# Unread constant products on TensorE before the first stage's value product and between the last tiles' products

### Which function is being tuned?

```python
# block 1, on layernorm(x)
attn = (q + k + v) / 3.0           # each _lin_lora(x, dequantised W, A, B)
x1 = x + _lin_lora(attn, Wo, A3, B3)
d = _lin_lora(silu(g) * u, Wd, A_down, B_down)
return x1 + d
# block 2: correlation of layernorm(x) with ctx by FFT, top 8 lags, softmax, weighted sum of shifted ctx
# block 3, on layernorm(x)
logits = jnp.einsum('bsd,ed->bse', x, route_w)
topk_v, topk_idx = jax.lax.top_k(logits, 1)
h = jnp.einsum('bsd,erd->bser', x, A)
out = jnp.einsum('bser,eor->bso', one_hot(topk_idx) * topk_v * h, Bw)
```

### What was edited?

`pe_mt_keep_warm` adds two float32 products of 128x128 by 128x512 into a PSUM bank that nobody reads them from, behind the transposes of input tiles 0 and 1 and ahead of `pe_mt(4)`. `pe_keep_warm` adds one product of the same size: ahead of `pe_turn_wh` of tiles 14 and 15, and behind `pe_turn_h` of tile 15. None of them waits on a semaphore or raises one.

```diff
+    def pe_mt_keep_warm(pe):
+
+        for _ in range(2):
+            nc.tensor.matmul(ps[:, 7], w3[:, 0, 0:P], w3[:, 1], start=True, stop=True)
...
+    def pe_keep_warm(pe):
+
+        nc.tensor.matmul(ps[:, KW], spec[:, INV], eb[:], start=True, stop=True)
...
             x_turn(pe, 0)
             x_turn(pe, 1)
+            pe_mt_keep_warm(pe)
             pe_mt(pe, 4)
...
             def piece(at):
                 if a := at(0, 4):
                     pe_q(pe, *a[:2])
+                if (a := at(5)) and a[0] >= TT - 2:
+                    pe_keep_warm(pe)
                 if a := at(5):
                     pe_turn_wh(pe, *a[:2])
...
                 if a := at(4):
                     pe_turn_h(pe, *a[:2])
+                if (a := at(4)) and a[0] == TT - 1:
+                    pe_keep_warm(pe)
```

### What did one profiled run look like?

How to read it: one execution, slowest core, us unless ns; L and a number is a source line. 1 busy time by engine, 2 the same in 40 slices (tenths; PEclk the granted TensorE clock), 3 DMA queues, 4 the chain that set the end, 5 groups by cost and what they waited for, 6 DMA issues and landing times.

```text
span 805.0 us, 10361 instructions
## 1 busy us (share of the span) xinstructions
PE 750.9 (93%) x3256; PEld 532.1 (66%) x3256; DVE 567.3 (70%) x1291; ACT 420.6 (52%) x759; POOL 242.2 (30%) x196
## 2 busy tenths in 40 slices
PE   3879999999999999999999999999999789989975
PEld 1335778777888888888888888887776334434433
DVE  5989774567897477557738656662446999999983
ACT  7794753655664264344445525531224666757651
POOL 0001221033363333243334243331121342344441
PEclk9999999999999999999999999999999998999997
DMA  7464210012323013103202201101333544626301
GB/s 223 135 246 144 69 53 1 1 40 66 109 88 106 14 50 120 40 20 99 79 26 79 89 30 39 66 29 46 80 90 86 118 132 138 169 87 173 97 27 40
DMA packets 31287, 67.27 MB, mean 84 GB/s; under 512 B 4801, under 2 KB 5185, under 8 KB 31233
## 3 DMA queue, kind: packets, MB, share of 16 engines
q1 hardware_dynamic: 31232, 66.60, 27.6%
HBM read 45.61 MB, written 4.19 MB: 62 GB/s over the span
## 4 chain that ended last, share of the span: by engine, by line
PE 68%; issue 13%; DVE 8%; POOL 7%; ACT 2%; DMA 1%; SPq 0%; POOLq 0%; DVEq 0%; ACTq 0%
PE ps L674 20%; PE ps L676 19%; PE ps L675 19%; POOL pn L1127 4%; PE ps L645 3%; POOL en L1076 2%; POOL pw L857 1%; DMA lb<-in_lora_attn_b 1%; PE ps L464 1%; PE ps L463 1%; PE ps L700 1%; PE ps L905 1%; DVE stats L535 1%; DVE piece_c L390 1%; PE ps L1215 1%
## 5 line engine op out<-in xcount | busy, mean ns | idle before, releaser
L674 PE MATMUL ps<-x_hi,w_hi 128*128 128x512 f32 x448 | 176.3, 393 | 0.2
L676 PE MATMUL ps<-x_hi,w_lo 128*128 128x512 f32 x448 | 174.7, 390 | 0.0
L675 PE MATMUL ps<-x_lo,w_hi 128*128 128x512 f32 x448 | 174.4, 389 | 0.0
L790 POOL TENSOR_TENSOR h_lo<-hf,h_hi 128x512 fp32r<-128x512 f32 x56 | 74.0, 1321 | 246.5 <-ACT h_hi L785 246.4
L799 DVE TENSOR_TENSOR acc<-acc,ps 128x512 f32<-128x512 f32 x112 | 76.4, 685 | 77.1 <-PE ps L676 77.1
L674 PEld LDWEIGHTS ps<-x_hi,w_hi 128*128 128x128 f32 x448 | 84.1, 188 | 21.7 <-issue 4.1
L778 DVE TENSOR_TENSOR hf<-hf,ps 128x512 f32<-128x512 f32 x56 | 38.4, 686 | 84.1 <-PE ps L676 84.1
L525 POOL TENSOR_TENSOR w_lo<-wt,w_hi 128x512 fp32r<-128x512 f32 x42 | 62.4, 1486 | 113.8 <-ACT w_hi L518 113.8
L676 PEld LDWEIGHTS ps<-x_hi,w_lo 128*128 128x128 f32 x448 | 84.1, 188 | 17.9
L675 PEld LDWEIGHTS ps<-x_lo,w_hi 128*128 128x128 f32 x448 | 84.2, 188 | 17.3
L772 ACT ACTIVATE hf<-ps 128x512 f32<-128x512 f32 x56 | 33.5, 598 | 107.6 <-PE ps L676 107.5
(11 more groups left out here) (153 smaller groups left out, 1326.5 us busy)
## 6 DMA issues: line engine op xcount, KB each, us to landing
codes_sb<-in_codes SPq DMA_DIRECT2D x40, 256.0 KB, 3.0
scale_sb<-in_scale_rows SPq DMA_DIRECT2D x80, 128.0 KB, 2.9
kc<-ku SPq DMA_DIRECT2D x64, 128.0 KB, 3.2
kx<-ku SPq DMA_DIRECT2D x32, 256.0 KB, 3.7
lft<-in_lora_ft SPq DMA_DIRECT2D x14, 512.0 KB, 4.4
acc<-in_x SPq DMA_DIRECT2D x4, 1024.0 KB, 7.7
ctx<-in_ctx SPq DMA_DIRECT2D x16, 256.0 KB, 4.2
out<-fin SPq DMA_DIRECT2D x16, 256.0 KB, 2.6
```

What stands on the lines that cost most here:

```text
L674: nc.tensor.matmul(bank, hi, rhs_hi, start=start, stop=False)
L675: nc.tensor.matmul(bank, hi, rhs_lo, start=False, stop=False)
L676: return nc.tensor.matmul(bank, lo, rhs_hi, start=False, stop=stop)
L790: nc.gpsimd.tensor_tensor(h_lo[:, c % 2, i], hf[:, i], h_hi[:, c % 2, i].bitcast(F32), ALU.subtract).then_inc(hlo_done, 1)
```

### How fast was the old version?

| what | us |
|---|---|
| time, median of 3 runs (806.5 to 807.59) | 807.56 |
| span of the profiled execution | 805.0 |
| TensorE busy | 750.9 (93%) |
| VectorE busy | 567.3 (70%) |
| ScalarE busy | 420.6 (52%) |
| TensorE idle before the transposes of tile 15, after them, and before its weighted rows' transpose | 0, 0.67, 1.33 |
| TensorE idle before tile 14's weighted rows' transpose | 1.54 |
| expert product (L1215) of tiles 13, 14 and 15 | 1.12, 1.35, 2.08 |
| transposes (L1156) of tiles 14 and 15 | 0.60, 1.06 |
| weighted rows' transpose (L1210) of tiles 14 and 15 | 0.33, 0.47 |

### Faster or slower?

Run time stayed within half a per cent, down by 0.33%.

The changed kernel took 804.35 us (median of 7 runs, 803.05 to 805.72) against 807.45 us before (7 runs, 805.88 to 808.05). The medians differ by 3.1 us. The ratio of all the runs is 0.9967 with a 95% interval of 0.9956 to 0.9978, which is 2.7 us (1.8 to 3.6). The profiled execution has a span of 802.2 us, against 805.0.

A forecast was written before the change was run, and what follows sets the result against it. TensorE, busy 93% of the span, was taken to bound the first stage and last tiles. Gains of 1.3 and 2.25 us sum to 3.55 off 807.56, or 804.0; a possible clock fall makes it 804.2 us, range 802.6 to 806.1.

The forecast's parts named there:

- the shorter pieces 0.7: Tail: the two short transposes, tile 14's expert product and the weight transpose together give another 0.7 us at full clock.
- The two large terms: Tail: at full clock tile 15's routing product gives 1.0 us and its expert product 0.95 us.
- overhang the wait for the copy by 0.4 us: Tail: unread product (about 1.07 us) behind tile 15's transposes exceeds PE's 0.67 us wait, costing 0.4 us.
- the tail's gain (2.25 us): Last tiles: net gain from the full clock, after the 0.4 us overhang, 2.25 us.
- the first stage gains 1.3 us: First stage: if the clock stays at 2.4 GHz, PE frees the buffer 1.8 us sooner; 1.3 us reaches the end.
- The cap: First stage: VectorE waits only 1.35 us for the value weights' buffer, so 1.3 of the 1.8 us counts.
- The step that failed: First stage: two unread products, 1.76 us, fit into the 2.40 us idleness before pair 4's product; clock may stay 2.4 GHz.
- The 30% for a fall at the later pause: First stage: the 3.33 us pause before the next transposes, made longer and earlier, brings the clock's fall; chance 30%.
- Its price of 1.6 us: First stage: a clock fall at the later pause takes back about 1.6 us of the gain.
- The slower case: Clock falls anyway: tail's unread products overhang by 1.4 and 0.8 us, later pause costs 1.6; about 810 us, slower chance 0.04.

### Why the total was right and one of its parts was luck

The prediction was 804.2 us, the measured time 804.35. The main cause of the measured outcome, 3.1 us less between the medians, is the clock of TensorE in the last two tiles. Between their dependent products the engine had pauses of 1.54, 0.67 and 1.33 us; in the profiled execution before, the granted clock then fell to 0.50 (1.2 GHz) at 793.2 us and stayed there. With the unread products it was 1.00 (2.4 GHz) to the last expert product, and the tail took 13.25 us instead of 15.94. With the tail's products alone the ratio to the kernel before was 0.9978 [0.9960, 0.9996]; with the same products of 16 columns instead of 512 it was 0.9998 [0.9977, 1.0020], with the tail at 15.82 us and the clock fallen.

The traces alone would leave a rival. Where the clock falls differs between executions of the same code, and the three profiled executions whose tail stayed at 2.4 GHz are also the three whose clock fell at 38 to 39 us; no kernel without a full tail product was profiled in such an execution. What speaks against it is the clock of all the executions. Averaged over the span it was 0.9883 in the 12 runs with the tail's products alone and 0.9850 both in the 35 runs of the kernel before and in the 10 with products of 16 columns. A line through those 35 runs gives 0.6 us less for each 0.001 of mean clock, so an estimate of 2.0 us for the difference; the ratio says 1.8. So the gain of the tail's products is shown to be the clock's.

Point by point:

- The prediction said that at the full clock tile 15's routing and expert products would give back 1.0 and 0.95 us and the shorter pieces 0.7. Measured in the profiled pair: 2.18 to 1.17, 2.08 to 1.12, and 0.22 + 0.46 + 0.14 = 0.82 us for tile 14's expert product, tile 15's transposes and its weighted rows' transpose. The two large terms were right; the 0.7 was a little low, and the times before (1.35 - 1.12, 1.06 - 0.60 and 0.47 - 0.33) already gave 0.83.
- It said that the unread product behind tile 15's transposes would overhang the wait for the copy by 0.4 us. This term was too large. From the start of the transposes to that of the routing product it is 794.63 - 793.33 = 1.30 us with it, and 794.89 - 793.62 = 1.27 us in the kernel that keeps only the first tail product: an overhang of 0.03 us. The prediction set the row's length, 1.02 us measured, against the wait. But rows of successive products overlap, and the routing product starts 0.87 us after the unread one.
- It took the tail's gain (2.25 us) as the same in each execution. The trace gave 2.69, the runs with the tail's products alone 1.8 us by their ratio, with an interval that holds both. A difference has a visible reason: without tail products the clock does not always fall at 793 us. In two executions without them (the kernels with only the first stage's products, of 512 and of 16 columns) it fell at 796.6 and 797.2 us, and the tail was 14.30 and 14.21 us long, so only about 1 us was left to gain.
- It said that with the clock held the first stage gains 1.3 us, not 1.8, because VectorE waits only 1.35 us for the buffer. Where the clock did hold throughout the stage, with the first stage's products alone, the stage took 59.66 us against 60.87, 1.21 less, with TensorE released from the loss of 8.83 - 7.03 = 1.80. The cap was read rightly.
- The step that failed is that the fall at 42 us follows from the pause of 2.40 us and that filling the pause keeps the clock up. In the profiled execution of the change the clock fell before 39 us, at the end of a long stretch in which TensorE was never idle. Two kernels without first-stage products did the same, so the pause is not needed for it. With products of 16 columns, which leave 1.48 us of pause, it did not fall there at all. What the full products did in the execution with the early fall was another thing: the clock was back at 1.00 by 42.1 us, and the value product of pair 4 took 7.03 us, where in those two kernels without them it was back only at 45.1 and 45.7 us and the product took 8.66 and 8.60. So up to the transposes at about 60 us the stage was 0.8 to 1.2 us shorter in all four executions with products in it than in the four without. That the work of the products does this is not shown, since those of 16 columns had it too, in one execution.
- The 30% for a fall at the later pause of 3.33 us was too low. The clock fell in that pause, in the transposes behind it or at the start of the last pair's product in three of the four executions with products in the first stage, and in two of the four without any. So the unread products are not needed for it and do not guard against it; whether they make it likelier, four against four cannot say. Its price of 1.6 us was about right in four of the five (1.5 to 1.7); in the profiled execution of the change it was 2.6, which is why the first stage there took 62.46 us against 60.87.
- The slower case, about 810 us, lets each unread product of the tail last 2.1 us but prices two of the three; the first would overhang its wait by 2.1 - 1.54 = 0.6 us more. No kernel of this study came out slower.

That the total came within 0.15 us of the median is luck. In the profiled pair the first stage lost 1.59 us, for which the prediction had booked a gain, and the unchanged middle, which it left out, happened to be 1.92 us shorter.

What the first stage adds to the time of the runs is not settled. With its products alone the ratio was 0.9985 [0.9968, 1.0002]; with one tail product besides, 0.9963 [0.9947, 0.9978], against 0.9974 [0.9955, 0.9993] for that tail product alone. All point the same way and to about 1 us, but none by more than its interval. The sum of the parts measured alone, 0.0022 + 0.0015 = 0.0037, agrees with the whole, 0.0033. Whether the second and third tail product are needed is open as well: with the first alone the clock held to the end in one execution; in another it fell at 797 us, ahead of the last product, as in an execution without any tail product; with three it held in both that were profiled.

With the same code in the first stage the clock fell at 42 us in two executions and at 38 to 39 in two others, and the four started TensorE within 0.8 us of each other. The Trainium skill, in "TensorE: Matmul & The Clock Gate", section "What's actually happening", says that the clock gate's watch on the engine runs freely and is not restarted by the kernel; the traces agree.

### What carries over to other kernels?

In a tail of small dependent products, look at the granted clock before the durations: if it has fallen while the engine waited, an unread product that fits into a wait costs almost nothing (0.03 us here) and can nearly halve the time of those that the end waits for (2.08 to 1.12 us). With 16 columns in place of 512 it gained nothing here. The longest pause ahead of the fall is the first place to try; that one product there is enough is not shown. Do not book such a gain for a pause in the middle on one trace: cut the spans of several executions at the same instructions, on both sides of each pause, and see whether the clock falls at the same place in each. Where many executions give a mean clock, compare that too.

### What had not been expected of the hardware

- The clock fell while TensorE's rows show no pause: from 27 to 39 us it was busy without a gap worth naming, and the granted clock went to 0.50 at 38 to 39 us in three executions of eight. The products just ahead of the fall have 48 weight rows of 128 (`pe_mt_adapters`, 3.7 us). Whether they have to do with it was not tested.
- Equal pauses have unequal consequences: the 3.33 us ahead of the transposes at about 61 us went by with the clock at 1.00 in two executions, and in three the clock fell to 0.50, in the pause itself or at most 1.4 us behind it. The two were those in which it had fallen at 42 us, the three those in which it had fallen at 38 to 39: an execution's falls go together.
- Unchanged code in the middle of the kernel took 716.02 to 718.00 us, a difference of two thirds of the effect under study. With spans alone from one execution each, the change of 3.1 us could not have been split.
